# Linear attention: context and output products of two sequences side by side in the two halves of TensorE

## What was changed

The two sequences' `key_context` products are issued one after the other to the two column halves of the array, and so are their `output` products. `mix` computes only the diagonal blocks, each sequence in its own rows of the array and each half of the heads in its own columns. The result of the second sequence's mix goes to the bank of `key_context`. One PSUM copy, and one VectorE product for each sequence, take the place of two. The context is loaded into both halves of the partitions, its high part is rounded by one ScalarE cast for all, and its low part moves from VectorE to GpSimd as one operation. The load of the context is issued earlier, the order of the slots changes, and the last two tiles' `pair` leave the loop. The diff is cut; `Bpart`, the end of the pipeline, follows the same pattern.

```diff
-        G = sb("G", [S, H0, S])
+        G = sb("G", [P, H0, S])
         bout, gain = sb("bout", [P, 1]), sb("gain", [P, 1])
-        cx, cxt = sb("ctx", [P, 2, D]), sb("cxt", [P, 2, KC, P])
+        cx, cxt = sb("ctx", [P, 2, 2, D]), sb("cxt", [P, 2, KC, P])
...
-        kc = sb("kc", [S, 2, HW])
+        kc = sb("kc", [P, HW])
...
-            with eng.Fori(0, TILES // 2 - 1) as it:
+            with eng.Fori(0, TILES // 2 - 2) as it:
                 for u in range(2):
                     pair(it * 2 + 1 + u, 1 - u)
+            pair(TILES - 3, 1)
+            pair(TILES - 2, 0)
...
-                sp.dma_start(cx[:, u, :], ins["ctx"][:, t, :]).then_inc(s[f"ctx_in{u}"], 16)
-                sp.dma_start(cxt[:, u, :, :], ins["ctxT"][:, t, :, :]).then_inc(s[f"ctx_in{u}"], 16)
+                for half in range(2):
+                    sp.dma_start(cx[S * half:S * half + S, u, :, :],
+                                 ins["ctx"][:, t, :].rearrange("(b c) d -> c b d", b=2)).then_inc(s[f"ctx_in{u}"], 16)
+
+            def load_transposed(t, u):
+                sp.dma_start(cxt[:, u, :, :], ins["ctxT"][:, t, :, :]).then_inc(s[f"cxt_in{u}"], 16)
...
+                    sp.wait_ge(s["cs_lo"], it * 2 + u + 1)
+                    load(it * 2 + u + 2, u)
                     sp.wait_ge(s["kc"], (it * 2 + u) * 2 + 2)
-                    load(it * 2 + u + 2, u)
+                    load_transposed(it * 2 + u + 2, u)
...
+            def context_rest(t, u):
+                pool.wait_ge(s["cs_hi"], t + 1)
+                nc.gpsimd.tensor_tensor(cs[S:P, :, :], cx[S:P, u, :, :], cs[S:P, :, :].bitcast(F32), ALU.subtract)\
+                    .then_inc(s["cs_lo"], 1)
+                pool.wait_ge(s["cs_lo"], t + 1)
...
+                norm(t + 1, 1 - u)
+                if later(t):
+                    channel_norm(t - 1)
+                for i in range(UN):
+                    queries(t + 1, 1 - u, i)
+                    if i == 5 and context_after(t):
+                        pool.wait_ge(s["q"], (t + 1) * UN + i + 1)
+                        context_rest(t + 2, u)
...
-            def context_rest(t, u):
-                for b in range(2):
-                    dve.wait_ge(s["cs_hi"], t * 2 + b + 1)
-                    nc.vector.tensor_tensor(cs[other(b), b, :], cx[own(b), u, :], cs[own(b), b, :].bitcast(F32),
-                                            ALU.subtract).then_inc(s["cs_lo"], 1)
...
-            def mixing(t, u, b):
-
-                if b == 0:
-                    dve.wait_ge(s["kexp"], at("kexp", t * UN + UN))
-                    nc.vector.reciprocal(krow[:, u, :], ksum[:, u, :]).then_inc(s["krow"], 1)
-                    dve.wait_ge(s["krow"], t + 1)
-                dve.wait_ge(s["mt"], t * 2 + b + 1)
-                pairs = mt_ps[:, :].rearrange("p (k m) -> p k m", k=KC)
-                for r in range(2):
-                    rows = slice(S * r, S * r + S)
-                    nc.vector.scalar_tensor_tensor(M[rows, KC * b:KC * b + KC, :], pairs[rows, :, S * r:S * r + S],
+            def mixing(t, u):
+
+                dve.wait_ge(s["kexp"], at("kexp", t * UN + UN))
+                nc.vector.reciprocal(krow[:, u, :], ksum[:, u, :]).then_inc(s["krow"], 1)
+                dve.wait_ge(s["krow"], t + 1)
+                for b, mixed in enumerate((mt_ps, kc_ps)):
+                    dve.wait_ge(s["mt"], t * 4 + 2 * b + 2)
+                    nc.vector.scalar_tensor_tensor(M[:, KC * b:KC * b + KC, :],
+                                                   mixed[:, 0:KC * S].rearrange("p (k m) -> p k m", k=KC),
                                                    float(DH0) ** -0.5,
-                                                   krow[rows, u, KC * b:KC * b + KC].unsqueeze(2).to_broadcast([S, KC, S]),
+                                                   krow[:, u, KC * b:KC * b + KC].unsqueeze(2).to_broadcast([P, KC, S]),
                                                    ALU.mult, ALU.mult).then_inc(s["mtev"], 1)
...
-                context_rest(t + 1, 1 - u)
...
-                    if i == 6 and ends:
+                    if i == 5 and later(t):
                         deviation(t - 1)
                 query_shift(t + 1, 1 - u, 0)
-                if ends:
+                if later(t):
                     variance(t - 1)
                 for i in range(1, UN):
                     query_shift(t + 1, 1 - u, i)
                     query_sum(t + 1, 1 - u, i - 1)
-                    if i == 2:
-                        mixing(t, u, 0)
-                    if i == 3 and ends:
+                    if i == 4 and later(t):
                         add(t - 1)
-                    if i == 6:
-                        mixing(t, u, 1)
+                    if i == 5:
+                        mixing(t, u)
...
-                for b in range(2):
-                    nc.scalar.copy(cs[own(b), b, :], cx[own(b), u, :]).then_inc(s["cs_hi"], 1)
+                if not isinstance(t, int) or t:
+                    act.wait_ge(s["lg"], at("lg", (t - 1) * 2 * UN + UN))
+                nc.scalar.copy(cs[:, :, :], cx[:, u, :, :]).then_inc(s["cs_hi"], 1)
...
-            def kc_out(t, b):
-                act.wait_ge(s["kc"], t * 2 + b + 1)
-                nc.scalar.copy(kc[:, b, :], kc_ps[0:S, :]).then_inc(s["kcev"], 1)
+            def kc_out(t):
+                act.wait_ge(s["kc"], t * 2 + 2)
+                nc.scalar.copy(kc[:, :], kc_ps[:, :]).then_inc(s["kcev"], 1)
...
-                context_rounded(t + 1, 1 - u)
                 for i in range(UN):
                     keys_out(t, i)
                     key_exp(t + 1, 1 - u, i)
                     if i == 1:
                         normed_rounded(t + 1)
-                    if i == 4 and not isinstance(t, int):
+                    if i == 2 and later(t):
                         biased(t - 1)
-                kc_out(t, 0)
-                query_exp(t + 1, 1 - u, 0)
                 for i in range(UN):
-                    if i < UN - 1:
-                        query_exp(t + 1, 1 - u, i + 1)
                     queries_out(t, i)
-                    if i == 3:
-                        kc_out(t, 1)
+                    query_exp(t + 1, 1 - u, i)
+                    if i == 1:
+                        kc_out(t)
+                    if i == 5 and context_after(t):
+                        context_rounded(t + 2, u)
...
+                for b in range(2):
+                    mm = nc.tensor.matmul(mt_ps[own(b), S * h:S * h + S], wv[:, h, :], wo[:, h, :], start=True, stop=True)
+                    if h == H0 - 1:
+                        mm.then_inc(s["gmm"], 1)
...
+            def key_context(t, u, r):
+
+                pe.wait_ge(s["ktev"], at("ktev", t * UN + KC + r + 1))
+                if r == 0:
+                    pe.wait_ge(s[f"cxt_in{u}"], (t - u) * 8 + 16)
+                    pe.wait_ge(s["mtev"], at("mtev", t * 2))
+                for b in range(2):
+                    mm = nc.tensor.matmul(kc_ps[own(b), :], cxt[:, u, r, S * b:S * b + S], kT[:, KC * b + r, :],
+                                          start=r == 0, stop=r == KC - 1)
+                    if r == KC - 1:
+                        mm.then_inc(s["kc"], 1)
+
+            def mix(t):
+
+                c.wait_alone("pe", pe, s["kcev"], at("kcev", t + 1))
                 for r in range(KC):
-                    key_context_part(t, u, b, r)
-
-            def key_context_part(t, u, b, r):
+                    for b, mixed in enumerate((mt_ps, kc_ps)):
+                        for side in range(2):
+                            h = 2 * r + side
+                            mm = nc.tensor.matmul(mixed[own(side), S * r:S * r + S], kc[own(b), S * h:S * h + S],
+                                                  G[own(b), h, :], start=True, stop=True)
+                            if r == KC - 1:
+                                mm.then_inc(s["mt"], 1)
+
+            def output(t, r):
+
                 if r == 0:
-                    pe.wait_ge(s["ktev"], at("ktev", t * UN + KC * b + KC))
-                    pe.wait_ge(s["kcev"], at("kcev", t * 2 + b))
-                mm = nc.tensor.matmul(kc_ps[0:S, :], cxt[:, u, r, S * b:S * b + S], kT[:, KC * b + r, :],
-                                      start=r == 0, stop=r == KC - 1)
-                if r == KC - 1:
-                    mm.then_inc(s["kc"], 1)
-
-            def mix(t, b):
-                pe.wait_ge(s["kcev"], at("kcev", t * 2 + b + 1))
-                pe.wait_ge(s["mtev"], at("mtev", t * 4 + b * 2))
-                for r in range(KC):
-                    mm = nc.tensor.matmul(mt_ps[:, P * r:P * r + P], kc[:, b, P * r:P * r + P],
-                                          G[:, 2 * r:2 * r + 2, :].rearrange("p h m -> p (h m)"), start=True, stop=True)
-                mm.then_inc(s["mt"], 1)
-
-            def output(t, b, r):
-                if r == 0:
-                    pe.wait_ge(s["mtev"], at("mtev", t * 4 + b * 2 + 2))
```

(140 more changed lines are left out.)

## What the kernel has to compute

```python
def _L0_xattn_ref(x, context, Wq, Wkv, Wout, b_out, g):
    q = jnp.einsum('oc,bcn->bon', Wq, x)
    kv = jnp.einsum('oc,bcn->bon', Wkv, context)
    k, v = jnp.split(kv, 2, axis=1)
    q = jax.nn.softmax(split_heads(q), axis=-2) * scale      # 8 heads of 64
    k = jax.nn.softmax(split_heads(k), axis=-1)
    v = split_heads(v)
    ctx = jnp.einsum('bhdn,bhen->bhde', k, v)
    out = jnp.einsum('bhde,bhdn->bhen', ctx, q)
    out = out.reshape(b, h * e, n)
    out = jnp.einsum('oc,bcn->bon', Wout, out) + b_out[None, :, None]
    mean = jnp.mean(out, axis=1, keepdims=True)
    var = jnp.var(out, axis=1, keepdims=True)
    return (out - mean) * jax.lax.rsqrt(var + 1e-05) * g
```

## Baseline

| | before |
|---|---|
| time, median of 3 | 3610.7 us |
| the profiled execution's own time | 3607.88 us |
| its span | 3606.2 us |
| busy in the span: TensorE, VectorE, ScalarE, GpSimd | 3277.2 us (91%), 2003.5 (56%), 1333.6 (37%), 1083.4 (30%) |
| granted TensorE clock, mean | 0.96 of full speed |
| linear attention, from G's copy to the last tile's `output` product | 456.8 us to about 1105 us of the span |
| in it, `key_context` matmuls (256 records of 616 ns) | 135.9 us |
| `output` matmuls (256 records of 614 ns) | 133.0 us |
| `mix` matmuls (256 records of 285 ns) | 37.0 us |

### Profiler output for the unedited kernel

How to read it: one execution, slowest core, us unless ns; L and a number is a source line. 1 busy time by engine, 2 the same in 40 slices (tenths; PEclk the granted TensorE clock), 3 DMA queues, 4 the chain that set the end, 5 groups by cost and what they waited for, 6 DMA issues and landing times. The chain is left out here.

```text
span 3606.2 us, 50524 instructions
## 1 busy us (share of the span) xinstructions
PE 3277.2 (91%) x16384; PEld 2518.7 (70%) x16384; DVE 2003.5 (56%) x3345; ACT 1333.6 (37%) x3580; POOL 1083.4 (30%) x1002
## 2 busy tenths in 40 slices
PE   5999879999986786999999999968799999999977
PEld 4888634444444655888888888856588888888866
DVE  6344378878873645555555555554544444444445
ACT  2222155565552313444444444422233333333333
POOL 1233223323330023333333333313522222222214
PEclk9999989999998897999999999999899999999998
DMA  4333310000000201111111111000211111111101
GB/s 142 99 98 95 114 58 12 17 12 12 17 6 6 94 15 45 51 39 50 39 50 39 50 39 50 24 9 0 68 39 49 38 50 52 43 49 38 40 21 47
DMA packets 168841, 163.57 MB, mean 45 GB/s; under 512 B 10608, under 2 KB 142320, under 8 KB 162208
## 3 DMA queue, kind: packets, MB, share of 16 engines
q1 hardware_dynamic: 168736, 162.13, 14.5%
HBM read 123.30 MB, written 38.80 MB: 45 GB/s over the span
## 5 line engine op out<-in xcount | busy, mean ns | idle before, releaser
L836 DVE TENSOR_TENSOR X<-X,at_ps_wo 128x512 f32<-128x512 f32 x128 | 88.0, 688 | 373.4 <-PE at_ps_wo L700 373.4
L1340 DVE TENSOR_TENSOR at_q_tok<-at_ps_q,at_rr 128x512 f32<-128x512 f32 x128 | 88.2, 689 | 316.2 <-POOL at_rr L1100 316.2
L598 POOL TENSOR_TENSOR at_prob<-at_prob,at_rc 128x1024 f32<-128x1024 f32 x32 | 61.0, 1906 | 604.9 <-DVE at_rc L865 604.9
L342 PE MATMUL kv_bank<-kv_w_hi,kv_ct_hi 128*128 128x512 f32 x512 | 207.8, 406 | 24.6 <-DVE kv_w_lo L260 24.6
L1247 ACT ACTIVATE at_q_tok<-at_ps_q 128x128 f32<-128x128 f32 x512 | 134.9, 278 | 245.0 <-PE at_ps_q L1143 245.0
L700 PE MATMUL at_ps_wo<-at_wo_hi,at_ot_hi 128*128 128x512 f32 x512 | 213.9, 418 | 11.3 <-DVE at_ot_lo L824 11.2
L1196 PE MATMUL at_ps_wo<-at_wo_hi,at_ot_hi 128*128 128x512 f32 x512 | 212.5, 415 | 12.2 <-DVE at_ot_lo L1324 12.2
L1143 PE MATMUL at_ps_q<-at_wq_hi,at_xt_hi 128*128 128x512 f32 x512 | 217.1, 424 | 6.5 <-POOL at_wq_lo L1084 3.9
L644 PE MATMUL at_ps_q<-at_xt_hi,at_wq_hi 128*128 128x512 f32 x512 | 213.3, 417 | 5.8 <-DVE at_xt_lo L884 5.8
L342 PE MATMUL kv_bank<-kv_w_lo,kv_ct_hi 128*128 128x512 f32 x512 | 204.4, 399 | 0.0
L342 PE MATMUL kv_bank<-kv_w_hi,kv_ct_lo 128*128 128x512 f32 x512 | 204.2, 399 | 0.0
(11 more groups left out here) (334 smaller groups left out, 8736.9 us busy)
## 6 DMA issues: line engine op xcount, KB each, us to landing
at_v_raw<-v_scratch SPq DMA_DIRECT2D x256, 128.0 KB, 3.0
v_scratch<-kv_vsb SPq DMA_DIRECT2D x32, 512.0 KB, 3.6
kT_scratch<-kv_kts SPq DMA_DIRECT2D x32, 512.0 KB, 4.1
at_wq_raw<-wq_dram SPq DMA_DIRECT2D x16, 1024.0 KB, 4.9
at_k<-kT_scratch SPq DMA_DIRECT2D x64, 256.0 KB, 2.6
at_wo_raw<-wo_dram SPq DMA_DIRECT2D x16, 1024.0 KB, 5.3
kv_kts<-wkv_dram SPq DMA_DIRECT2D x4, 1024.0 KB, 6.2
kv_ct<-ctxT_dram SPq DMA_DIRECT2D x16, 256.0 KB, 4.4
```

Source lines behind the costliest of these rows:

```text
L342: mm = nc.tensor.matmul(bank[BANK_OF[i]][:, :], a[:, u, k, :], b[:, k, HALF * i:HALF * i + HALF], start=k == 0 and j == 0, stop=k == KC - ...
L598: nc.gpsimd.tensor_tensor(half, half, over_keys(rc[:, :]), ALU.mult).then_inc(s["prob"], 1)
L836: nc.vector.tensor_tensor(tile, tile, wo_ps[:, :], ALU.add).then_inc(s["xacc"], 1)
L1340: nc.vector.tensor_tensor(q_tok[:, t % 2, :, :], q_ps[t % 2][:, :, :], rr[:, t % 2, :].unsqueeze(2).to_broadcast([P, GROUP, HD]), ALU.mult)\
```

## Forecast, written ahead of the run

The prediction took linear attention to be bound by TensorE, with VectorE coming near; a tile of 38.73 us falls by about 5.5 us, over some 15 tiles 80 us, so 3610.7 - 80 = 3530 us, range 3490 to 3585.

## Timing with the edit

New time over old: 0.9736, so faster.

The changed kernel takes 3517.52 us (median of 4 runs, 3513.47 to 3522.74) against 3611.97 us of the kernel before on the same chips: a ratio of 0.9736, 95% interval 0.9714 to 0.9758, or 94.5 us less.

What follows compares the result with a forecast made beforehand.

Steps and rivals of the forecast that it cites:

- The direction: Whole kernel: faster 0.91, same 0.03, slower 0.06.
- the place: The linear attention stage: the whole gain falls there, and nothing outside this stage changes.
- the main cause: TensorE's key-context and output products: eight pairs a tile, one product in each column half, overlap and save time.
- The price of a pair: Key-context and output pairs: 1.01 us if fully overlapped, about 1.5 us if only the middle is shared; 6 us saved taken.
- The mix: TensorE's mix, 1.16 us twice, becomes sixteen small quarter-array products; 0.5 us counted for it.
- VectorE as the next limit: VectorE's chain: about 29 us busy, its waits making a tile of 32 to 33 us likely, taking part of TensorE's gain.
- The idle time ahead of the output products: TensorE before the first output product: the idle 1.48 us is partly filled by the new order.
- The ends: Whole pipeline, no separate term for its ends: about 5.5 us a tile over some 15 tiles, 80 us.
- a share left to VectorE: Steady tile: VectorE's chain takes an unsized part of what TensorE gives, leaving a fall of about 5.5 us.

## Review

### Why the prediction was right

The forecast was 3530 us with a range of 3490 to 3585 us, and 3517.5 us was measured. The direction, the place and the main cause held; several terms of the sum were off, and partly evened out.

**The main cause.** The kernel is 94.5 us faster because two products of 64 columns of the array, one in each column half, now run at the same time when they are issued next to each other. One f32 product of 512 columns took 1.01 us before, and two take 1.01 us after. In the changed kernel with the two halves placed apart, with full-width operations between them in all but the last two tiles, the time went from 3517.5 back to 3602.2 us: 84.7 of the 94.5 us. All the other parts of the change together left nothing of the gain in the steady tiles (38.76 us a tile against 38.68 before). The page "TensorEngine Tiling (Array Packing)" of the Trainium skill says under "Theoretical Speedup" that a dimension of at most 64 gives up to a factor of 2. The trace agrees, with the full factor.

**The price of a pair, which was mis-sized.** The prediction stated 8.1 us a tile for full overlap and 4 us if the halves shared only the middle, since each product is two records issued in order, and took 6. It is 8.1: the second record of one half does not hold up the first of the other. The prediction also said that no row shows two column halves side by side, and there the trace of the kernel before was read too little. In its last tile all `output` products of one sequence are issued right before all those of the other, which write the other column half (start, us, engine, line, operation):

```profile
1066.24 3.62 PE L2647 MATMUL lin_ps_out<-lin_qT,lin_M 128*64 128x512 f32 x8 [0.59 <-issue]
...
1099.62 5.42 PE L2647 MATMUL lin_ps_out<-lin_qT,lin_M 128*64 128x512 f32 x16
```

Eight records of one half took 3.62 us, and the sixteen of both took 5.42 and not 7.2 us, at a granted clock of 1.00 in both places: the halves already ran at the same time for about two products.

**The mix, of which the prediction counted 0.5 us without saying whether as cost or as gain.** The sixteen quarter-array products take 0.63 us together where the two groups took about 1.08 us each, so 1.5 us fell away. As a cost, 0.5 us was near the 0.63; as a gain, it was 1.0 us too small. The 32 records have 32 x 64 = 2048 columns, and the sixteen before had 16 x 128 = 2048 as well, so it is not fewer columns but their running side by side on the quarters of the array that made it shorter.

**VectorE as the next limit: right as a reservation, wrong in its mechanism.** The forecast of 32 to 33 us a tile (33.27 measured) let VectorE take back part of what TensorE gave, by its busy time of about 29 us and its waits. The busy time came as said (34.58 of 40 us, or 28.8 us a tile). With 1.28 us of work put back on VectorE in each tile, though, where it otherwise waits, the kernel took 3520.1 us, which the runs can't tell from 3517.5. What takes the gain back is the place of VectorE's operations in its fixed order. It makes `M`, the matrix that the `output` products read, behind query 5, while TensorE is through the mix at 707.19 us and out of other work at about 710 us, and so stands still until 713.83 us. With the add one place and the mixing two places earlier the kernel took 3507.2 us, and with the context's rounding and low part two places earlier as well 3494.0 us.

**The idle time ahead of the output products, judged the wrong way.** The prediction had the new order fill part of the 1.48 us. That wait did go, but one of 3.71 us for `M` took its place. Before, VectorE made the half of `M` that is needed first behind query 2, 5.5 us ahead of its use, so `M` held nothing up. The change makes both halves behind query 5, and TensorE comes to that place sooner. The prediction had no term for this move of its own change.

**The clock, which was missing from the sum.** Before, it stayed at 1.00 in this stage's steady part. Now the idle 3.71 us is followed by work at 0.50, the level of 1.2 GHz, which cost 2.9 us in one tile (7.05 us instead of 4.2) and 1.6 us in another (653.12 - 647.36 = 5.76 us instead of 4.2). The steady stretches show 0.84 to 0.96. Where the long idle times were removed by the two placements, the clock was 1.00 again.

**The ends, under-counted.** The prediction took 5.5 us over some 15 tiles. The twelve steady tiles give 12 x 5.4 = 65 us. The start of the pipeline gives 10.6 us (the first `back`, the last norm's transposes, at 538.24 us instead of 548.88) and its end 15.3 us (100.13 us from the thirteenth to the last `back`, now 84.81). At the end the products stand next to one another with little else to do: in the last tile the sixteen records of `key_context` take 3.65 us, as long as eight took before, and the sixteen of `output` 3.65 instead of 5.42.

**What was luck.** A fall of 5.5 us a tile was forecast and 5.4 us came, but not by the forecast terms. The forecast was the terms of TensorE, 6 and 0.5 us and a part of 1.48, less a share left to VectorE that no row sized. The pairs gave 2.1 us more than said; the longer idle time and the clock, which were not in the sum, took it back. What put the time 12.5 us under the forecast are mostly the ends: they gave 25.9 us, where 5.5 us for each of the three tiles beyond the twelve would be 16.5. The rest is rounding and the 3.7 us between the medians (94.5) and the stage in the profiled executions (90.8).

### What to carry to other kernels

Where a product fills only half of the array's columns, issue two independent ones back to back with their results in the two halves of the partitions; the distance matters: with full-width operations between the two halves a tile took 38.76 us, as much as before (38.68), where side by side it took 33.27. After making the busiest engine faster, look in its timeline for the waits that it now reaches early, and move the small operations that end them forward in the other engines' fixed orders; moving four of them gave some 20 us here. An idle time of a few us on TensorE is to be priced with the work behind it at the lower clock: behind 3.71 us it cost 1.6 to 2.9 us more here. Look also at the ends of the loop in the trace before, where the same products stand in another order: they can show a price that the steady part does not.

### What the runs showed of the hardware

- Four records of two f32 products of 128x64 by 512 columns, issued half by half (two records for one half, then two for the other), take 1.01 us; two such products in one half take 1.86 us. Eight records of one half and then eight of the other take 5.42 us, where eight of one half take 3.62.
- Sixteen f32 products of 64x64 by 64 columns over the four quarters of the array, 32 records, take 0.63 us, some 20 ns for each record.
- The granted clock fell to 0.50 behind an idle time of 3.71 us, in one tile at once and in another about 1 us into the work. Behind one of 2.28 us two stretches of 2 us had a mean of 0.59 and 0.55. In the kernel before, whose longest idle time in the steady tiles was 1.48 us, and in the kernel with all four small operations moved forward, with none over 1.3 us, it stayed at 1.00.
- The subtraction of 64x1024 elements took 2.38 us on GpSimd and 1.28 us on VectorE.
